# Loading x and context in the first stage, filling the table in the projection, turning the expert projections in the scan

**Profiler page.** The page is one execution under the profiler, slowest core; times in us unless marked ns, Lnnn a source line. Parts: engine busy times, 40 slices in busy tenths (PEclk is TensorE's granted clock), DMA queues, the critical chain, the costliest instruction groups (busy, mean ns, idle before and its releaser), DMA issues. The chain is left out here.

```text
span 1179.3 us, 19220 instructions
## 1 busy us (share of the span) xinstructions
PE 806.0 (68%) x5756; PEld 626.4 (53%) x5756; DVE 825.6 (70%) x2123; ACT 485.7 (41%) x932; POOL 564.2 (48%) x674
## 2 busy tenths in 40 slices
PE   3763904667676757999988288878888507999900
PEld 2323901333334645777766067666667406999900
DVE  1893819999993665888886468898887505656557
ACT  1873504544443333444443155444443104666500
POOL 1000325666563456777876431344444652666621
PEclk9885555887887558999999589898888557999955
DMA  4535992776730125543330500000000012232142
GB/s 112 192 144 72 331 354 100 209 186 152 194 93 22 43 46 116 90 98 86 71 71 1 154 1 2 1 20 20 20 20 20 26 48 55 67 83 73 52 139 75
DMA packets 83669, 108.00 MB, mean 92 GB/s; under 512 B 18497, under 2 KB 51060, under 8 KB 81409
## 3 DMA queue, kind: packets, MB, share of 16 engines
q1 hardware_dynamic: 65024, 77.73, 25.3%
q0 software_dynamic: 6992, 26.92, 5.9%
q10 hardware_dynamic: 11568, 2.31, 1.6%
HBM read 73.60 MB, written 34.24 MB: 91 GB/s over the span
## 5 line engine op out<-in xcount | busy, mean ns | idle before, releaser
L1239 POOL TENSOR_TENSOR xa_hid_lo<-xa_hid,xa_hid_hi 128x512 fp32r<-128x512 f32 x96 | 134.6, 1417 | 51.1 <-ACT xa_hid_hi L1169 50.9
L1169 ACT ACTIVATE xa_hid_hi<-xa_hid 128x512 fp32r<-128x512 f32 x128 | 79.9, 632 | 116.5 <-DVE xa_hid L1206 115.8
L710 POOL TENSOR_TENSOR qs<-state,qrep 128x512 f32<-128x512 f32 x64 | 80.5, 1268 | 66.0 <-PE ps_o L764 40.2
L1206 DVE SCALAR_TENSOR_TENSOR xa_hid<-xa_ps_h,xa_gates 128x512 f32<-128x512 f32 x128 | 85.3, 685 | 35.9 <-PE xa_ps_h L1114 28.2
L775 PE MATMUL ps_g<-wsel,esel 128*16 128x512 f32 x64 | 43.2, 764 | 93.6 <-POOL wsel L718 93.4
L2015 POOL DMA_INDIRECT mixed_scr<-mo_y,mo_where x78 | 76.8, 985 | 42.2 <-POOL mo_where L2012 30.3
L764 PE MATMUL ps_o<-qs,ident 128*128 128x256 f32 x256 | 86.0, 495 | 0.0
L764 PEld LDWEIGHTS ps_o<-qs,ident 128*128 128x128 f32 x256 | 60.4, 248 | 45.7 <-issue 33.9
L668 ACT ACTIVATE state<-ps_state 128x256 f32<-128x256 f32 x128 | 42.2, 381 | 92.1 <-DVE ps_work L734 90.5
L2093 ACT ACTIVATE mo_gel<-mo_ps_h,mo_b 128x256 f32<-128x256 f32 x156 | 61.7, 475 | 39.4 <-PE mo_ps_h L2047 39.3
L2056 PE MATMUL mo_ps_y<-bT,mo_gel 128*128 x624 | 75.9, 275 | 0.0
(11 more groups left out here) (282 smaller groups left out, 2384.6 us busy)
## 6 DMA issues: line engine op xcount, KB each, us to landing
slots_scr<-empty_rows POOLq DMA_DIRECT2D x17, 1056.0 KB, 5.8
krep<-k_scr SPq DMA_DIRECT2D x64, 256.0 KB, 4.8
qrep<-q_scr SPq DMA_DIRECT2D x64, 256.0 KB, 7.5
xa_gates<-gate_scr SPq DMA_DIRECT2D x8, 2048.0 KB, 14.8
mo_rows<-slots_scr SPq DMA_DIRECT2D x39, 132.0 KB, 2.2
mo_mixed<-mixed_scr SPq DMA_DIRECT2D x8, 512.0 KB, 3.9
xs<-in_x_dram SPq DMA_DIRECT2D x8, 256.0 KB, 3.1
k_scr<-kT SPq DMA_DIRECT2D x8, 256.0 KB, 9.2
```

The source lines that it names most:

```text
L710: nc.gpsimd.tensor_tensor(qs[hc % 2][:, :, t % HC, :], kept[t % 2][:], qrep[c % 2][:, :, t % CH, :], ALU.mult).then_inc(qs_made, 1)
L1169: nc.scalar.activation(hid_hi[m % NS][:], hid[m % NB][:], ACT.Identity).then_inc(high, 1)
L1206: nc.vector.scalar_tensor_tensor(out=hid[m % NB][:], in0=ps_h[m % NB][:], scalar=0.0, in1=gates[j][:, m // XC, :], op0=ALU.max, op1=ALU.mu ...
L1239: nc.gpsimd.tensor_tensor(hid_lo[m % NS][:], hid[m % NB][:], hid_hi[m % NS][:].bitcast(F32), ALU.subtract).then_inc(low_pool, 1)
```

**Starting point.**

| what | value |
|---|---|
| median of 3 runs | 1186.04 us (1183.43 to 1187.36) |
| the profiled execution, its time and its span | 1181.0 us, 1179.3 us |
| busy: TensorE, VectorE, ScalarE, GpSimd | 806.0, 825.6, 485.7, 564.2 us |
| GB/s moved in the slices 59 to 88, 88 to 118, 118 to 147, 147 to 177 us | 144, 72, 331, 354 |
| the first stage's small column loads are issued until | 11.0 us |
| a fill of the table: size, median from issue to landing | 1056.0 KB, 5.8 us |
| krep and qrep loads: size, median from issue to landing | 256.0 KB, 4.8 and 7.5 us |

**Task.**

```python
# delta-rule attention
k = short_conv(x @ Wk.T + bk); q = short_conv(x @ Wq.T + bq); v = silu(short_conv(x @ Wv.T + bv))
beta = sigmoid(x @ Wbeta.T + bbeta)
k = k / (norm(k) + eps); v = v / (norm(k before) + eps); q = q / (norm(q) + eps)
for t in range(64):                                   # a scan over time
    S = S + beta[t] * outer(k[t], v[t] - k[t] @ S)
    o[t] = q[t] @ S
x = layernorm(x + rmsnorm(o) @ Wo.T + bo)
# expert mix: ctx_512 holds weights, itok the experts' numbers
h = relu(einsum('edi,bsi->bsed', proj_in, x)); o = einsum('eid,bsed->bsei', proj_out, h)
gate = einsum('bks,bkse->bse', ctx_512, one_hot(itok, 8))
x = layernorm(x + einsum('bsei,bse->bsi', o, gate))
# ffn block: attention, then the top 2 of 8 experts for each token
x = layernorm(x + ffn(x))
```

**Patch.** The first stage no longer loads the expert projections; it loads all of x and the context into memory of their own. The projection issues all 17 fills, once x and the context have landed. The scaling stage issues none. The delta stage loads the expert projections into kT's memory, turns four blocks at a time on TensorE at the steps 9, 15, ..., 51, and copies them on ScalarE two steps later.

```diff
@@ decoder_layer
-        weights_stage(nc, a, w, sem)
...
+            with ExitStack() as opening:
+                w["xs"] = opening.enter_context(nc.sbuf_tensor("xs", [P, G * TILES, D], F32))
+                w["x_in"] = [sem("x_in0"), sem("x_in1")]
+                weights_stage(nc, a, w, sem)
+                project_stage(nc, a, w, scr, sem)
@@ new
+def load_x(eng, a, w, begin, end, j):
+    x = a["x"].rearrange("b s d -> (b s) d")
+    eng.dma_start(w["xs"][:, begin * TILES:end * TILES, :],
+                  x[begin * GT:end * GT, :].rearrange("(n p) d -> p n d", p=P)).then_inc(w["x_in"][j], 16)
@@ weights_stage, sync
-            sp.dma_start(raw_pin[:], a["L0_xattn_proj_in"].rearrange("e (c p) i -> p (e c) i", p=P)).then_inc(raw_in, 16)
-            sp.dma_start(raw_pout[:], a["L0_xattn_proj_out"].rearrange("e i d -> i e d")).then_inc(raw_in, 16)
-            sp.wait_ge(raw_in, 7 * 16)
+            load_x(sp, a, w, 0, 1, 0)
+            load_x(sp, a, w, 1, G, 1)
+            for t, name in ((w["pick_w"], "ctx_512"), (w["pick_e"], "itok_BxS2xS_0_7")):
+                for b2 in range(2):
+                    src = dram_ap(a[name], b2 * XK * S, [[S, XK], [2 * XK * S, B // 2], [1, S]])
+                    sp.dma_start(t[b2 * XK:(b2 + 1) * XK, :, :], src).then_inc(w["picks_in"], 16)
+            sp.wait_ge(raw_in, 5 * 16)
@@ project_stage, gpsimd
-            for g in range(G):
-                pool.wait_ge(x_turned, g + 1)
-                blank_rows(pool, w, scr, g)
+            pool.wait_ge(x_in[1], 16)
+            pool.wait_ge(w["picks_in"], 64)
+            for i in range(BLANKS):
+                blank_rows(pool, w, scr, i)
@@ scale_stage, scalar: the four context loads are gone; gpsimd:
-            for c in range(NCH):
-                group(c, c % 2)
-                blank_rows(pool, w, scr, G + c)
-            blank_rows(pool, w, scr, G + NCH)
+            all_groups(pool, group)
@@ delta_stage, sync, after the waits for the stores of k and q
+            sp.dma_start(raw_pin, a["L0_xattn_proj_in"].rearrange("e (c p) i -> p (e c) i", p=P)).then_inc(raw_in, 16)
+            sp.dma_start(raw_pout, a["L0_xattn_proj_out"].rearrange("e i d -> i e d")).then_inc(raw_in, 16)
@@ delta_stage, scalar: RAW_AT, RAW_STEP, RAWS = 9, 6, 8
+            def copy_raw(b):
+                act.wait_ge(raw_turned, b + 1)
+                at = 4 * b % (XE * XC)
+                dst = w["pinT"] if 4 * b < XE * XC else w["poutT"]
+                nc.scalar.activation(dst[:, at:at + 4, :], ps_w[:], ACT.Identity).then_inc(raw_copied, 1)
...
+                if t > RAW_AT and (t - RAW_AT) % RAW_STEP == 2 and (t - RAW_AT) // RAW_STEP < RAWS:
+                    copy_raw((t - RAW_AT) // RAW_STEP)
@@ delta_stage, tensor
+            def turn_raw(b):
+                if b == 0:
+                    pe.wait_ge(raw_in, 32)
+                else:
+                    pe.wait_ge(raw_copied, b)
+                for i in range(4):
...
+                    last = nc.tensor.transpose(ps_w[:, i, :], part, w["ident"][:])
+                last.then_inc(raw_turned, 1)
...
+                if t >= RAW_AT and (t - RAW_AT) % RAW_STEP == 0 and (t - RAW_AT) // RAW_STEP < RAWS:
+                    turn_raw((t - RAW_AT) // RAW_STEP)
```

More of the change, by code:

```diff
@@ L129, in decoder_layer @@
         with ExitStack() as early:
[L130 to L133, removed]
+            for name, shape, dt in (("empty_rows", [P, WIDE, XCOLS], F32), ("vT", [P, S, B], F32), ("kT", [P, S, B], F32),
+                                    ("qT", [P, S, B], F32), ("pick_w", [P, B // 2, S], F32), ("pick_e", [P, B // 2, S], I32)):
+                w[name] = early.enter_context(nc.sbuf_tensor(name, shape, dt))
+            w["picks_in"] = sem("picks_in")
+            with ExitStack() as opening:
[3 more added lines that the diff above has]
+                project_stage(nc, a, w, scr, sem)
             for name in ("krep", "qrep"):
@@ L138, in decoder_layer @@
             w["kq_in"] = [sem("kq_in0"), sem("kq_in1")]
-            w["pick_w"] = early.enter_context(nc.sbuf_tensor("pick_w", [P, B // 2, S], F32))
-            w["pick_e"] = early.enter_context(nc.sbuf_tensor("pick_e", [P, B // 2, S], I32))
-            w["picks_in"] = sem("picks_in")
             scale_stage(nc, a, w, scr, sem)
@@ L162, in decoder_layer @@
         moe_stage(nc, a, w, scr, out, sem)
+def load_x(eng, a, w, begin, end, j):
+    x = a["x"].rearrange("b s d -> (b s) d")
+    eng.dma_start(w["xs"][:, begin * TILES:end * TILES, :],
+                  x[begin * GT:end * GT, :].rearrange("(n p) d -> p n d", p=P)).then_inc(w["x_in"][j], 16)
 def weights_stage(nc, a, w, sem):
-    raw_in, col_in, made, set_up, turned, moved_even, moved_odd, folded = (
-        sem(n) for n in ("raw_in", "col_in", "made", "set_up", "turned", "moved_even", "moved_odd", "folded"))
+    raw_in, col_in, made, set_up, turned, moved, folded = (
+        sem(n) for n in ("raw_in", "col_in", "made", "set_up", "turned", "moved", "folded"))
     with ExitStack() as ctx:
@@ L171, in weights_stage @@
         raw_b = ctx.enter_context(nc.sbuf_tensor("raw_b", [H, D], F32))
[L172 to L175, removed]
+        bank = ctx.enter_context(nc.psum_tensor("turn", [P, 4, P], F32))
         bank_b = ctx.enter_context(nc.psum_tensor("turn_b", [P, H], F32))
@@ L205, in _ @@
             act.wait_ge(turned, 1)
[L206 to L211, removed]
+            nc.scalar.copy(w["wT"][:], bank[:]).then_inc(moved, 1)
         @block.gpsimd
@@ L237, in _ @@
             pe.wait_ge(set_up, 3)
[L238 to L252, removed]
+            pe.wait_ge(raw_in, 5 * 16)
+            for i in range(4):
+                last = nc.tensor.transpose(bank[:, i, :], raw[:, i, :], w["ident"][:])
+            last.then_inc(turned, 1)
             nc.tensor.transpose(bank_b[:], raw_b[:], w["ident"][0:H, 0:H]).then_inc(turned, 1)
@@ L256, in _ @@
         def _(dve):
[L257 to L262, removed]
+            dve.wait_ge(turned, 2)
             nc.vector.tensor_copy(w["wbT"][:], bank_b[:].unsqueeze(2).to_broadcast([P, H, HD])).then_inc(set_up, 1)
@@ L302, in project_stage @@
 def project_stage(nc, a, w, scr, sem):
-    x_in = [sem("x_in0"), sem("x_in1")]
+    x_in, xs = w["x_in"], w["xs"]
     (x_turned, xT_ready, proj_done, padded, first_tap, beta_ready, taps_done, sig_ready, v_ready, zeroed) = (
@@ L310, in project_stage @@
     cols, taps = w["cols"], w["taps"]
-    x = a["x"].rearrange("b s d -> (b s) d")
     with ExitStack() as ctx:
@@ L314, in mem @@
             return [ctx.enter_context(nc.sbuf_tensor(f"{name}{i}", shape, F32)) for i in range(2)]
-        xs = mem("xs", [P, TILES, D])
         xT = mem("xT", [P, GT])
@@ L328, in project_stage @@
         block = ctx.enter_context(nc.Block())
[L330 to L341, removed]
         @block.gpsimd
@@ L355, in turn @@
             def turn(x, j):
-                pe.wait_ge(x_in[j], (x - j) * 8 + 16)
-                if not isinstance(x, int) or x >= 2:
+                if first(x):
+                    pe.wait_ge(x_in[0], 16)
+                elif x == 1:
+                    pe.wait_ge(x_in[1], 16)
+                if x >= 2:
                     pe.wait_ge(xT_ready, x - 1)
                 for i in range(TILES):
-                    last = nc.tensor.transpose(ps_t[j][:, i * P:(i + 1) * P], xs[j][:, i, :], w["ident"][:])
+                    last = nc.tensor.transpose(ps_t[j][:, i * P:(i + 1) * P], xs[:, x * TILES + i, :], w["ident"][:])
                 last.then_inc(x_turned, 1)
@@ L375, in _ @@
             turn(0, 0)
-            all_groups(pe, group)
+            for g in range(G):
+                group(g, g % 2)
         @block.scalar
@@ L483, in _ @@
         def _(act):
[L484 to L487, removed]
             def squares(x, j):
@@ L624, in delta_stage @@
         oT = w["bT"]
+        free = w["kT"][:].rearrange("p t b -> p (t b)")
+        raw_pin = free[:, 0:XE * XC * D].rearrange("p (n d) -> p n d", d=D)
+        raw_pout = free[:, XE * XC * D:XE * XC * D + XE * XH].rearrange("p (e i) -> p e i", e=XE)
+        ps_w = ctx.enter_context(nc.psum_tensor("ps_w", [P, 4, P], F32))
+        raw_in, raw_turned, raw_copied = (sem("de_" + n) for n in ("raw_in", "raw_turned", "raw_copied"))
+        RAW_AT, RAW_STEP, RAWS = 9, 6, 2 * XE * XC // 4
         block = ctx.enter_context(nc.Block())
@@ L776, in gate @@
                                  start=(e == 0), stop=(e == XE - 1)).then_inc(gated, 1)
+            def turn_raw(b):
[3 more added lines that the diff above has]
+                    pe.wait_ge(raw_copied, b)
+                for i in range(4):
+                    t = 4 * b + i
+                    if t < XE * XC:
+                        part = raw_pin[:, t, :]
+                    else:
+                        t -= XE * XC
+                        part = raw_pout[:, t // XC, (t % XC) * P:(t % XC + 1) * P]
```

(2 more changed lines are left out.)

**Effect.** New time over old: 0.9718, so faster.

The kernel takes 1151.12 us, median of four runs (1150.23 to 1153.01), against 1186.68 us before in the same comparison (1183.43 to 1187.36): a ratio of 0.9718, 95% interval 0.9696 to 0.9741. The profiled executions took 1151.77 and 1181.0 us, so the two traces can explain 29.2 of the 35.6 us between the medians. The execution profiled before lies at the low end of that kernel's runs, which reach from 1180.74 to 1190.14 us with those beside the experiments; the traces do not place the other 6 us.

The account below looks back on a forecast made before the run. The prediction took three joins, not the matrix engine, to set the time where the change acts. From 1186 us it took 9 for the opening and 14 for the scaling stage's end, added 2 for the scan: 1165 us, range 1153 to 1177.

Parts of the forecast that it names:

- the fill's move: End of the scaling stage: fill moved into the projection, giving back about 14 of VectorE's 23.56 us idle.
- 9 us in the opening stage: Opening stage: ends near 17 us with the first x already there, about 9 us less, waiting for x included.
- the issue of the context: Opening stage: sync queue's issue of x and context, or the small column loads, expected to end it near 17 us.
- 2 us for the turning in the scan: Scan: some 13 us of added transposes and copies, charged 2 us for delays that get through.
- no idle time before its product: Scan: VectorE sets the pace without idle time before its product, while TensorE and ScalarE wait.
- way to a slower kernel: Scaling stage, opening and scan: no gain, each turned bank delaying the state copy; 1186 + 9 = 1195 us, chance slower 0.04.

**Why the prediction was right and wrong.**

The main cause of the measured outcome is the fill of the table, taken out of the scaling stage. With the fill alone put back the kernel took 1171.6 us instead of 1151.1; with the fill alone moved in the kernel before, 1164.3 us instead of 1185.2. Nine fills of 1056 KB shared the transfer engines with the replicated loads that the sync queue issues. The queue needed 39.2 us to issue 32 loads with the fill beside them, 20.4 us without, and the scan begins only when the queue has issued its last store: at 175.37 us, behind a store issued until 174.83 us, before, and at 142.29 us, behind one issued until 141.74 us, after. The bytes agree. While the 32 loads were issued the transfer engines were fully busy before and after (busy shares 1.02 and 1.01). From the queue's first store to its last they moved 350 GB/s for 55.47 us before and 278 GB/s for 34.52 us after, that is 19.4 and 9.6 MB; the difference of 9.8 MB is about the nine fills (9.7 MB). The Trainium skill's page "DMA: Bandwidth & Descriptors", section "Issuing engines are not separate DMA queues", says that transfers started by the scalar, sync and gpsimd engines run on the same 16 engines and interleave; the put-back run agrees, its fills on GpSimd's queue stretching the loads on the sync engine's queue to 37.1 us.

The prediction had 1165 us (range 1153 to 1177) and foresaw faster. The direction held; the time came out at 1151.12 us, below the range. Point by point:

- It expected the fill's move to give back 14 of VectorE's 23.56 us of idle time ahead of the scan. The mechanism was right, the term too small: 20.95 us came back, and 2.61 us of idle time are left. The prediction read eight loads in 10.13 us but did not price them without the fill; each group then takes 5.1 us. The trace before had that price: later, in the scan, with no fill on the way, eight such loads were issued in 5.0 to 6.5 us. It also counted the context loads among what shares the engines in that stretch; they had landed before it, as the engines moved nothing from 112 us until the first store at 119.36 us.
- It expected 9 us in the opening stage, waiting for x included. This step failed: the traces show 3.27 us. The wait for x is gone (2.8 of the 4.08 us that the prediction read as such lay behind the block's end at 23.61 us), but the block's end, which had hung on the landing and turning of the expert projections, now hangs on the issue of the context, which keeps the sync queue busy until 22.46 us. The prediction had named that issue as a limit and put its end near 17 us. With the context loads alone taken off that queue the projection begins at 17.49 us instead of 23.16; with the expert projections alone loaded and turned in the opening again, at 31.96 us.
- It left out the other end of the context's move. Before, ScalarE issued the four context loads at the start of the scaling stage and stood idle for 10.43 us ahead of its first square; the traces gain 8.86 us up to there. With the context loads alone put back the wait is 10.70 us and the kernel took 1157.0 us instead of 1151.1. The prediction counted those loads only as traffic.
- It charged 2 us for the turning in the scan. The traces show 2.64 us, and three scans with turning against three without differ by 2.2 us. VectorE has no idle time before its product, as expected, but from its first operation to its last it takes 186.3 us instead of 185.2; the rest, 1.1 us by the means, lies behind its last operation, within the scatter there.
- Its way to a slower kernel asked for three things: replicated loads that hold the queue without the fill, x and context that hold the opening as long as the projections did, and transposes that delay the state copy by 1.09 us eight times. Only the second came about, with the projection's block starting at 23.12 us instead of 23.61.

By the traces the gains and the loss sum to 3.27 + 8.86 + 20.95 - 2.64 - 1.14 = 29.3 us, where the prediction had 9 + 14 - 2 = 21.

**What to carry to other kernels.**

When an engine waits at the end of a block, look at who still issues there, then at what shares the transfer engines with those transfers: bulk traffic that nothing needs soon belongs in a stretch where nobody waits for transfers. A load that is moved takes its issue along, so price the issue on both queues: what it frees at the old place (8.86 us here) and what it holds at the new one (5.67 us). When the longest wait of a block is removed, the block ends with the next longest, which may be a queue and no engine at all.

**What was not expected of the hardware.**

In these traces the time to issue a transfer grew with what was still to be moved ahead of it or beside it. The first k store of the scaling stage, with an idle queue, was issued in 0.37 us; replicated loads of the same 256 KB took 0.64 us each in a row of eight alone, and up to 1.72 us (13.75 over 8) with the fill beside them. The same four context loads were issued in 9.0 us on ScalarE's queue, in 17.8 us on the sync queue behind 2 MB of x, and in 21.9 us behind 2 MB of expert projections as well. That the issue waits for earlier transfers to drain is read from this pattern; no run takes it apart further. The section of the Trainium skill's page "DMA: Bandwidth & Descriptors" named above says that the time to start a transfer is usually small relative to the transfer itself; here the measurement differs: the four context loads of 512 KB took 9.0 us of ScalarE's queue, about as long as one of them takes to land (7.6 and 9.8 us).

The projection hardly noticed the fill. All 17 fills in a row took a median of 22.9 us to land instead of 5.8, but from the projection's first transposes to the scaling stage's first matrix work it took 70.9 us with all 17 beside it, and 70.3 us with eight, in the run with the fill alone put back.
